# Attention computed twice as scores, with the keys on partitions for the exponentials and the causal mask on GpSimd

### Which function is being tuned?

```python
def _mha(x, y, wq, wk, wv, li1_w, li1_b, ..., causal):
    xn = _ln(x, lnx_g, lnx_b)
    yn = _ln(y, lny_g, lny_b)
    q = jnp.einsum('bsc,hcd->bhsd', xn, wq)
    k = jnp.einsum('btc,hcd->bhtd', yn, wk)
    v = jnp.einsum('btc,hcd->bhtd', yn, wv)
    a = jax.nn.softmax(jnp.einsum('bhsd,bhtd->bhst', q, k) * D ** (-0.5), axis=-1)
    if causal:                      # after the softmax; the rows are not renormalised
        s, t = (a.shape[-2], a.shape[-1])
        mask = (jnp.arange(t)[None, :] > jnp.arange(s)[:, None]).astype(a.dtype)
        a = a * mask
    o = jnp.einsum('bhst,bhtd->bhsd', a, v)
    o = o.transpose(0, 2, 1, 3).reshape(x.shape[0], x.shape[1], H * D)
    x_out = x + o @ li1_w + li1_b
    h = jax.nn.gelu(_ln(x_out, ln3_g, ln3_b) @ li2_w + li2_b, approximate=False)
    return x_out + h @ li3_w + li3_b

x = layernorm(x + retention(x))
x = layernorm(x + cross_attention(ln2(x + self_attention(ln1(x))), context))
x = layernorm(x + experts(x))
```

### Which lines change?

The exponentials are made where the values need them, with the keys on partitions, so nothing is transposed after them. The scores are computed with the queries on partitions as before, now as 16 matmuls of one head each on 32 rows of the array (`rows_of(g)`), only to take the row maxima. The negated maxima, split in two parts, are transposed by one matmul, copied out by ScalarE, and added in PSUM by 16 more 32-row matmuls (`subtract_maxima`) onto a second computation of the scores with the keys on partitions (`scores_by_key`), in the same four banks. ScalarE then takes four exponentials of 512 columns. Denominators come from four matmuls with a matrix of ones. The division is a seed exp(-ln d) on ScalarE with one Newton step in three VectorE operations. In self attention four affine selects on GpSimd zero the masked half of the exponentials. The block-diagonal copies of the keys (`kd`), their zeroing, the transposes of the exponentials and the copies of them by VectorE are gone. The slots of all engines are reordered, VectorE now trails seven slots, and PSUM banks and the joins of phases are reassigned.

```diff
+        E = [carve(f"E{p}", [S, 4, 512]) for p in range(2)]
+        EM = carve("EM", [S, 4, 512])
...
-            bQ, bK, bO, bE = bank[0], bank[1], bank[2], bank[3]
-            bS = bank[4:8]
-
-            def k_rows(g):
-                return bK[32 * g:32 * g + 32, 0:HG * TK].rearrange("p (h t) -> p h t", h=HG)
-
+            bS, bQ, bK, bO, bD = bank[0:4], bank[4], bank[5], bank[6], bank[7]
+
+            def rows_of(g):
+                return slice(32 * g, 32 * g + 32)
 
...
-                def scores(b, p, hg):
+                def scores(b, p):
+                    after(pe, b, freed["bS"])
                     wait(pe, P["qe"], b)
                     wait(pe, P["ke"], b)
...
+                    wait(pe, P["ex"], b - 1)
+                    for hg in range(HG):
+                        for g in range(4):
+                            last = pe.matmul(bS[g][:, hg * TK:(hg + 1) * TK], qT[p][rows_of(g), hg * S:(hg + 1) * S],
+                                             kT[p][rows_of(g), hg * TK:(hg + 1) * TK], start=True, stop=True)
+                            if hg == HG - 1:
+                                last.then_inc(P["s"].sem, 1)
+
+                @per_batch
+                def scores_by_key(b, p):
+                    wait(pe, P["max"], b)
+                    for hg in range(HG):
+                        for g in range(4):
+                            pe.matmul(bS[g][0:TK, hg * S:(hg + 1) * S], kT[p][rows_of(g), hg * TK:(hg + 1) * TK],
+                                      qT[p][rows_of(g), hg * S:(hg + 1) * S], start=(hg == 0), stop=False, skip_group_check=True)
+
+                @per_batch
+                def transpose_maxima(b, p):
+                    if isinstance(b, int) and b == 0:
+                        pe.wait_ge(const_ready, 1)
+                    wait(pe, P["hl"], b)
+                    if self_attention and live(b + 1):
+                        wait(pe, P["qe"], b + 1)
                     else:
-                        wait(pe, P["rbe"], b - 1)
+                        wait(pe, P["ve"], b)
                     free(pe)
+                    pe.transpose(bQ[:, 0:S], parts[:, :, :].rearrange("p a b -> p (a b)"), ident[:, :]).then_inc(P["mt"].sem, 1)
+
+                @per_batch
+                def subtract_maxima(b, p):
+                    wait(pe, P["me"], b)
+                    for hg in range(HG):
+                        for g in range(4):
+                            last = pe.matmul(bS[g][:, hg * S:(hg + 1) * S], sel[rows_of(g), hg, :], partsT[rows_of(g), :],
+                                             start=False, stop=(hg == HG - 1), skip_group_check=True)
+                            if hg == HG - 1:
+                                last.then_inc(P["st"].sem, 1)
+
+                @per_batch
+                def denominators(b, p):
+                    after(pe, b, freed["bD"])
+                    wait(pe, P["ex"], b)
+                    wait(pe, P["tw"], b - 1)
                     for g in range(4):
-                        last = pe.transpose(bE[0:TK, g * S:(g + 1) * S], E[p][:, hg, g * TK:(g + 1) * TK], ident[:, :])
-                    last.then_inc(P["et"].sem, 1)
+                        last = pe.matmul(bD[rows_of(g), :], ones[0:TK, 0:32], E[p][0:TK, g, :], start=True, stop=True)
...
                 def weighted_values(b, p):
                     after(pe, b, freed["bO"])
                     wait(pe, P["ve"], b)
-                    wait(pe, P["ete"], b)
-                    wait(pe, P["res"], b - 1)
+                    wait(pe, P["mk"] if self_attention else P["ex"], b)
+                    wait(pe, P["res"], b - (1 if self_attention else 2))
+                    weights = EM if self_attention else E[p]
                     for hg in range(HG):
                         for g in range(4):
                             h = 4 * hg + g
-                            last = pe.matmul(bO[32 * g:32 * g + 32, hg * S:(hg + 1) * S], vv[p][0:TK, h * AD:(h + 1) * AD],
-                                             ET[0:TK, hg, g * S:(g + 1) * S], start=True, stop=True)
+                            last = pe.matmul(bO[rows_of(g), hg * S:(hg + 1) * S], vv[p][0:TK, h * AD:(h + 1) * AD],
+                                             weights[0:TK, g, hg * S:(hg + 1) * S], start=True, stop=True)
                     last.then_inc(P["av"].sem, 1)
 
                 @per_batch
...
+                        scores(*at(2))
+                        project_q(*at(1))
                         project_k(*at(1))
-                        transpose_exp(*at(3), 3)
+                        denominators(*at(3))
+                        scores_by_key(*at(2))
+                        transpose_maxima(*at(2))
                         project_out(*at(4))
+                        subtract_maxima(*at(2))
+                        project_v(*at(1))
+                        transpose_normed(*at(0))
+                    else:
+                        transpose_maxima(*at(2))
+                        project_k(*at(1))
+                        subtract_maxima(*at(2))
                         project_q(*at(1))
...
+                        transpose_normed(*at(0))
                         project_out(*at(4))
...
+                        project_v(*at(1))
+                        scores(*at(1))
+                        denominators(*at(2))
+                        weighted_values(*at(2))
+                        scores_by_key(*at(1))
                 return slot
 
...
+                def maxima_transposed(b, p):
+                    wait(act, P["mt"], b)
+                    wait(act, P["st"], b - 1)
+                    act.activation(partsT[:, :], bQ[:, 0:S], ACT.Copy).then_inc(P["me"].sem, 1)
+
+                @per_batch
+                def exponentials(b, p, g):
+                    if g == 0:
                         after(act, b, freed["E"])
...
+                        if isinstance(b, int) and b == 0:
+                            act.preload_act_table_set("natural_log_exp_and_others")
+                    wait(act, P["st"], b, g + 1)
+                    wait(act, P["dn"], b - 2)
+                    if self_attention:
+                        wait(act, P["mk"], b - 2, g + 1)
+                    else:
+                        wait(act, P["av"], b - 2)
+                    act.activation(E[p][0:TK, g, :], bS[g][0:TK, :], ACT.Exp).then_inc(P["ex"].sem, 1)
+
+                @per_batch
+                def log_of_denominators(b, p):
+                    wait(act, P["dn"], b)
+                    wait(act, P["seed"], b - 1)
+                    act.activation(lnD[:, :], bD[:, :], ACT.Ln).then_inc(P["lnd"].sem, 1)
+
+                @per_batch
+                def reciprocal_seeds(b, p):
+                    wait(act, P["lnd"], b)
+                    wait(act, P["tw"], b - 1)
+                    wait(act, P["o1"], b - 1)
+                    act.activation(seed[:, :], lnD[:, :], ACT.Exp, scale=-1.0).then_inc(P["seed"].sem, 1)
 
                 def slot(at):
                     if self_attention:
-                        queries(*at(2))
-                        half_of_keys(*at(2))
-                        exponentials(*at(3), 2)
-                        exponentials(*at(3), 3)
-                        tokens_and_keys(*at(1))
-                        values(*at(2))
+                        keys_of(*at(1))
+                        queries(*at(1))
+                        log_of_denominators(*at(3))
+                        maxima_transposed(*at(2))
+                        keys(*at(1))
+                        reciprocal_seeds(*at(3))
                         exponentials(*at(2), 0)
                         exponentials(*at(2), 1)
-                        spread_reciprocals(*at(3))
+                        exponentials(*at(2), 2)
+                        exponentials(*at(2), 3)
+                        tokens(*at(0))
...
-                def half_of_keys(b, p):
...
+                def maximum(b, p, g):
+                    wait(dve, P["hl"], b - 2)
+                    wait(dve, P["s"], b, g + 1)
+                    dve.tensor_reduce(mx[p][:, g, :], bS[g][:, 0:HG * TK].rearrange("p (h t) -> p h t", h=HG), AX.X, ALU.max,
                                       negate=True).then_inc(P["max"].sem, 1)
 
                 @per_batch
...
                 def high_part(b, p):
-                    wait(dve, P["rd"], b, 1)
-                    wait(dve, P["rt"], b - 1)
-                    dve.tensor_copy(parts[:, :, 0:HG].bitcast(F32R), rden_g).then_inc(P["rd"].sem, 1)
+                    wait(dve, P["max"], b)
+                    wait(dve, P["mt"], b - 1)
+                    dve.tensor_copy(parts[:, :, 0:HG].bitcast(F32R), mx[p][:, :, :]).then_inc(P["hl"].sem, 1)
 
                 @per_batch
                 def low_part(b, p):
...
+                    wait(dve, P["hl"], b, 1)
+                    dve.tensor_tensor(parts[:, :, 16:16 + HG].bitcast(F32R), mx[p][:, :, :], parts[:, :, 0:HG], ALU.subtract)\
```

(116 more changed lines are left out.)

281 lines of the change are left out of this document (84 added, 197 removed), and 3 rows, old and new, of the table A_STEPS.

### What does the profiler show before the change?

The page is one execution under the profiler, slowest core; times in us unless marked ns, Lnnn a source line. Parts: engine busy times, 40 slices in busy tenths (PEclk is TensorE's granted clock), DMA queues, the critical chain, the costliest instruction groups (busy, mean ns, idle before and its releaser), DMA issues. The chain is left out here.

```text
span 682.2 us, 17008 instructions
## 1 busy us (share of the span) xinstructions
PE 573.2 (84%) x4294; PEld 411.3 (60%) x4295; DVE 477.3 (70%) x1500; ACT 417.9 (61%) x1715; POOL 219.9 (32%) x343
## 2 busy tenths in 40 slices
PE   5778874899999999979799999999988981088882
PEld 1334433567676766659766777777767980056661
DVE  1878885688888888856437888888873763047673
ACT  3555650898888888848538878887864760033330
POOL 3365562111111111117411222221222654515454
PEclk9999995999999999989959999999996995579996
DMA  7300185000000000000000000000000000121000
GB/s 203 87 12 12 32 278 183 1 1 2 1 0 0 0 0 0 2 1 3 1 0 1 3 1 0 0 0 0 0 1 1 2 1 24 54 63 32 18 18 9
DMA packets 18030, 17.91 MB, mean 26 GB/s; under 512 B 5006, under 2 KB 14991, under 8 KB 17819
## 3 DMA queue, kind: packets, MB, share of 16 engines
q1 hardware_dynamic: 16731, 15.20, 7.7%
q0 software_dynamic: 1248, 2.11, 1.0%
HBM read 15.19 MB, written 4.08 MB: 28 GB/s over the span
## 5 line engine op out<-in xcount | busy, mean ns | idle before, releaser
L824 ACT ACTIVATE arena<-bank,mx 128x128 f32<-128x128 f32 (+1 forms) x512 | 169.8, 356 | 42.9 <-DVE mx L947 32.8
L691 PE MATMUL bank<-kd,qT 128*128 128x512 f32 (+1 forms) x256 | 111.2, 527 | 1.6 <-DVE xin L1277 1.6
L824 ACT ACTIVATION_READ_ACCUMULATOR arena<-bank,mx 128x1 f32 x512 | 110.3, 215 | 0.0
L705 PEld LDWEIGHTS bank<-ident,arena 128*128 128x128 f32 (+1 forms) x512 | 57.1, 144 | 50.5 <-issue 50.4
L705 PE MATMUL bank<-ident,arena 128*128 128x128 f32 (+1 forms) x512 | 80.7, 280 | 5.1 <-DVE arena L961 2.3
L947 DVE TENSOR_REDUCE mx<-bank 128x4 f32<-128x512 f32 (+1 forms) x128 | 72.7, 573 | 4.9 <-PE bank L691 3.7
L1073 POOL TENSOR_TENSOR rs<-ve,mhalf 128x1 f32<-128x1 f32 x32 | 17.6, 551 | 142.9 <-DVE ve L918 138.6
L957 DVE TENSOR_TENSOR arena<-bank,later 128x512 f32<-128x512 f32 x64 | 44.1, 689 | 15.0 <-PE bank L705 13.4
L1067 POOL TENSOR_TENSOR rs<-ve,mhalf 128x1 f32<-128x1 f32 x32 | 18.0, 563 | 107.6 <-DVE ve L884 107.6
L961 DVE COPY arena<-bank 77x512 f32<-77x512 f32 x64 | 43.7, 683 | 12.2 <-PE bank L705 11.1
L941 DVE COPY kd<-bank 32x512 f32<-32x512 f32 (+1 forms) x64 | 37.6, 588 | 12.6 <-PE bank L673 10.7
(11 more groups left out here) (201 smaller groups left out, 1420.4 us busy)
## 6 DMA issues: line engine op xcount, KB each, us to landing
egu<-in_egu SPq DMA_DIRECT2D x1, 2816.0 KB, 10.4
sorted_x<-in_blank_rows SPq DMA_DIRECT2D x1, 1483.5 KB, 6.7
arena<-sorted_x SPq DMA_DIRECT2D x23, 64.5 KB, 1.9
xT<-in_xT SPq DMA_DIRECT2D x16, 64.0 KB, 2.0
edn<-in_edn SPq DMA_DIRECT2D x2, 512.0 KB, 11.4
a1li<-in_a_li SPq DMA_DIRECT2D x3, 256.0 KB, 2.9
a2li<-in_a_li SPq DMA_DIRECT2D x3, 256.0 KB, 3.2
decay<-in_decay SPq DMA_DIRECT2D x1, 512.0 KB, 4.6
```

The costliest lines, as they stand in the source:

```text
L691: pe.matmul(bS[hg][:, 0:4 * TK], qT[p][:, hg * S:(hg + 1) * S], kd[p][:, hg, :, 0:TK], start=True, stop=True).then_inc(P["s"].sem, 1)
L705: last = pe.transpose(bE[0:TK, g * S:(g + 1) * S], E[p][:, hg, g * TK:(g + 1) * TK], ident[:, :])
L824: last = act.activation(E[p][:, hg, g * TK:(g + 1) * TK], bS[hg][:, g * TK:(g + 1) * TK], ACT.Exp, bias=mx[p][:, hg, g:g + 1], accum_out=d ...
```

### How fast was the old version?

| | |
|---|---|
| median of 3 runs | 685.64 us (683.83 to 686.38) |
| the profiled execution: its own time, its span | 683.95 us, 682.2 us |
| busy in the span: TensorE, weight loads | 573.2 us, 411.3 us |
| busy in the span: VectorE, ScalarE, GpSimd | 477.3 us, 417.9 us, 219.9 us |
| 60 us of self attention (200 to 260 us): TensorE, VectorE, ScalarE, GpSimd busy | 59.39, 52.05, 50.26, 8.17 us |
| 60 us of cross attention (400 to 460 us): TensorE, VectorE, ScalarE, GpSimd busy | 60.00, 51.77, 48.34, 14.69 us |
| granted TensorE clock in both of these stretches | 1.00 |
| first and last row maximum (VectorE, line 947) | 122.6 and 505.0 us |
| project_out of one batch and of the next in cross attention (TensorE, line 741) start at | 420.76 and 430.19 us |
| transposes of the exponentials in self attention (TensorE, line 705): 256 instructions, mean | 39.9 us, 278 ns |
| exponentials, both attentions (ScalarE, line 824): 512 instructions, mean | 169.8 us, 356 ns |
| their accumulator reads (ScalarE, line 824): 512 instructions, mean | 110.3 us, 215 ns |

### What did the forecast say?

TensorE's queue was taken to bind both attentions before, a chain through the four score banks after. Savings of 16 x 2.1 + 16 x 1.2 = 53 us, less about 10 for fills and drains, gave 643 us, range 610 to 678.

### Did it help?

The kernel now needs 3.0% less time.

The changed kernel takes 660.94 us, median of 4 runs (660.68 to 669.97), against 685.11 us for the kernel before: a ratio of 0.9697 (95% interval 0.9651 to 0.9743), 3% faster. The forecast was 643 us. The profiled execution took 661.02 us, with a span of 659.3 us.

The account below looks back on a forecast made before the run.

Parts of the forecast that it names:

- 16 x 2.1 + 16 x 1.2 = 53 us saved in the slots: Steady slots of both attentions: 2.1 us saved per self-attention batch and 1.2 per cross-attention batch, over 16 batches each.
- about 10 given back in deeper fills and drains: Pipeline ends, assigned to no particular stage: deeper filling and draining would cost about 10 us of the 53 saved.
- TensorE's queue binds before: Both attentions of the kernel before: TensorE's in-order queue is the limit, busy 59.39 and 60.00 of 60 us.
- TensorE sheds 6.6 us and gains 3.8, and then needs 8.5 us: Self-attention batch: four score products (4.1 us) and 16 transposes (2.5) leave; score sets, denominators and subtraction come.
- A slot of cross attention takes 9.4 us: Kernel before, cross attention: one batch's slot was read from the trace as 9.4 us.
- The 11.2 us of self attention: Kernel before, self attention: one slot, from one first transpose to the next, was read as 11.2 us.
- A new chain through the score banks binds, at 9.1 and 8.2 us: Changed attentions: scores, maxima, second scores and exponentials share four banks, one batch at a time; 9.1 us self, 8.2 cross.
- the 32-row tiles overlap: TensorE in both attentions: tiles on different rows or columns overlap, so each score set costs about 1.0 us.
- the way to a slower kernel, 780 us: 32-row matmuls do not overlap, adding some 6.5 us a batch to TensorE; chance of any slower kernel 0.11.
- VectorE and ScalarE did fall under 7.5 us a batch: Changed attentions: VectorE and ScalarE were each forecast to need under 7.5 us.
- GpSimd's four selects are off the path: Self attention: selects of 512 columns at an estimated 1.4 us; GpSimd about 7 us a batch, off the path.

### Why was the prediction wrong in its size?

The forecast was 643 us, a gain of 6.2%, with a range down from 678 to 610 us; the kernel took 660.94 us against 685.11, a ratio of 0.9697 (0.9651 to 0.9743). The sign was right, the time lay in the range, and the gain was half of what was forecast.

**The main cause of the outcome.** The change shortens a slot of self attention, the steady time per batch, from 11.09 to 9.56 us, and that stage by 22.4 us of a span that is 22.9 us shorter.
**Two terms of the sum failed.** The forecast was 16 x 2.1 + 16 x 1.2 = 53 us saved in the slots and about 10 given back in deeper fills and drains. Measured, the slots saved 16 x 1.53 + 16 x 0.88 = 38.6 us, 14 less. Self attention's stage then gave back 2.1 us of its 24.5, and cross attention's all of its 14.1 and 1.0 more: fills and drains took 17 us, 7 more than forecast.

**Fills and drains cost "about 10" us: mis-sized, because they were counted at the full clock.** The profile of the kernel before showed a clock of 0.50 from 340 to 355 us, where its cross attention starts. In the changed kernel TensorE idles 2.9 us ahead of the stage and some more inside it, and the clock then stayed low over most of three slots, of which the two whole ones took 15.5 us each. With both kernels given unused products at this join, and a clock of 1.00 there in both, the change is worth 36.6 us and not 24.2: about 12 of the 18 us by which the forecast missed are the clock, and the other 6 are the slots, net of the 10 us that had been put aside. A longer filling is the likely reason for the longer low stretch, as the first batches now pass through scores, maxima, second scores, transposed maxima, subtraction and exponentials; no run undid the new joins or this chain, so that is not shown. What idling did is shown by the runs with unused products: with eight the clock held until a wait of 1.6 us and fell to 0.50 behind it (653.46 us); with that wait filled too, it held. The Trainium skill, in "TensorE: Matmul & The Clock Gate", Part 1, says that the reduced clock is the default and that activity lifts it. The fall behind idle stretches agrees; that the clock stayed at 0.50 for 45 us in which TensorE was busy for 41.91 us does not, and there the measurement decides.

**That 643 us came back with unused products is partly luck.** The slots saved 14 us less than forecast. Against that stand fills that are cheaper at the full clock than the 10 us put aside (about 4 us in the two attentions, whose stages differ by 22.6 and 12.2 us where slots save 24.5 and 14.1), and the 4.8 us that the kernel before loses to its own low clock and that this run has won back too. These errors pull against each other.

**TensorE's queue binds before: only in part.** It was busy 59.39 of 60 us, but VectorE and ScalarE were not far behind (52.05 and 50.26), each in a fixed order. With 12 of 16 transposes left out, 1.3 us of TensorE's time by their pace of 0.11 us each, the slot of self attention fell by 0.33 us and that of cross attention by 0.27. Copies of VectorE at a quarter of their width gave 0.35 and 0.03, one wide exponential for four heads, which took 2.8 us a batch off ScalarE, 0.22 and nothing. All three together gave 1.29 and 0.72, in self attention about all that TensorE had shed. The change relieves three engines at once, and that it therefore gains what no single cut does is inferred from the likeness of 9.80 us with the joint cut to 9.56; the parts of the change itself were not undone one by one.

**TensorE sheds 6.6 us and gains 3.8, and then needs 8.5 us: it needs 9.3.** The timeline of the kernel before, one slot of self attention, of which two groups stand in the earlier trace rows (236.03 and 237.04 us):

```profile
228.94 1.03 PE L691 MATMUL bank<-kd,qT 128*128 128x512 f32 x2
229.82 0.63 PE L705 MATMUL bank<-ident,arena 128*128 128x128 f32 x4
230.29 1.02 PE L691 MATMUL bank<-kd,qT 128*128 128x512 f32 x2
231.35 1.16 PE L673 MATMUL bank<-ynT,a1wk 128*128 128x128 f32 x8
232.35 0.60 PE L705 MATMUL bank<-ident,arena 128*128 128x128 f32 x4
232.78 1.06 PE L741 MATMUL bank<-a1li,oN 128*128 128x128 f32 x8
233.68 1.06 PE L665 MATMUL bank<-xnT,a1wq 128*128 128x128 f32 x8
234.57 0.27 PE L726 MATMUL bank<-ident,parts 128*128 128x128 f32 x1
234.68 1.02 PE L691 MATMUL bank<-kd,qT 128*128 128x512 f32 x2
235.23 0.87 PE L734 MATMUL bank<-partsT,bc_sel 128*128 128x128 f32 x4
...
237.53 1.02 PE L691 MATMUL bank<-kd,qT 128*128 128x512 f32 x2
238.39 1.02 PE L681 MATMUL bank<-a1wv,ynT 128*128 128x512 f32 x2
```

Each group is read from its start to the next one's. The 6.6 us were busy times of groups (66.0 / 16 and 39.9 / 16), in which the tail of a group counts again though the next one already runs in it. Start to start the four wide score products take 3.35 us and the sixteen transposes 1.85, so these two terms are 5.2 us. A term was left out: the transpose and the spreading of the reciprocals go too, another 0.9 us. What came in was sized well: 1.1, 1.1, 1.0 and 0.6 us, and 0.2 for the transpose of the maxima, which had been counted in the chain alone. So about 6.1 us left and 4.0 came. Also, products that stayed became dearer: the query projection takes 1.00 us where it took 0.89, the output projection 0.99 where it took 0.90; so TensorE is busy for 9.3 us of a slot, and waits 0.2 to 0.8 us on top. In cross attention the same reading gives 4.9 us out and 3.8 in, and the query projection went from 0.81 to 1.00 us. The Trainium skill, in "TensorEngine Tiling (Array Packing)", Key Properties, says that a change of the tiling mode drains the array. The dearer projections would fit that, but the key projection of the kernel before took 1.00 us too, among full 128x128 tiles, so no run here shows the drain.

**A slot of cross attention takes 9.4 us: misread.** The start of 420.76 us belonged to a group cut by the edge of the window (four of eight instructions in it); the whole group starts at 420.22. From one transpose of a normed batch to the next it is 9.96 us. (The 11.2 us of self attention were one slot; the mean of eight is 11.09.)

**A new chain through the score banks binds, at 9.1 and 8.2 us: not borne out in the steady slots.** Four maxima over half of the keys shorten that chain by about 1 us in self attention, and the slots stayed at 9.57 and 9.08 us. In cross attention TensorE is busy for 60.00 of 60 us and its groups, start to start, fill the whole 9.08 us, so by this trace its own issue sets the slot there; no run took work off TensorE in the changed kernel to test it.

**Right:** the 32-row tiles overlap. Thirty-two instructions take 1.10 us, so the way to a slower kernel, 780 us, did not open. VectorE and ScalarE did fall under 7.5 us a batch (40.12 and 35.50 of 60 us in self attention are 6.4 and 5.7). GpSimd's four selects are off the path: they end at 209.19 us, 6.5 us ahead of the next product with the values, and at 641 ns each they cost less than half of the 1.4 us put on each.

### What carries over to other kernels?

Size the work that an engine sheds by start to start, not by the busy time of its groups, and take starts from whole groups. Where three engines are each over 80% busy in fixed orders, as here, relief of one alone can buy little: 0.2 to 0.35 us a slot in self attention, against 1.29 for all three. Read the granted clock at every join of stages: a change can lose there what its steady slots win, and a few unused wide products in the gaps are a cheap test (here ten gave 18.2 us). Then compare the kernels with such products in both, as the kernel before may be losing time there too.

### What did the runs show of the hardware?

- The low clock lasted very different times at the same join: about 19 us in the kernel before, 50 in the changed one, 27 in the changed one with eight unused products. TensorE was busy for most of that time (41.91 of 45 us in the changed kernel, 12.56 of 15 in the kernel before). What ends it was not settled.
- An affine select of 128x512 float32 on GpSimd takes 641 ns, less than a tensor-tensor operation of 128x256 there (768 ns), and four follow each other in 2.39 us.
- Float32 matmuls of 128 columns on four groups of 32 rows, writing to four banks, overlap: 32 instructions follow each other in 1.1 us; weight loads of 32 rows by 128 columns kept up (32 in 0.98 us).
